# Expert down products of a Flamingo block: two of three chunks in three fp32r passes, the copies moved between engines

**Profile.** The page is one execution under the profiler, slowest core; times in us unless marked ns, Lnnn a source line. Parts: engine busy times, 40 slices in busy tenths (PEclk is TensorE's granted clock), DMA queues, the critical chain, the costliest instruction groups (busy, mean ns, idle before and its releaser), DMA issues.

```text
span 892.2 us, 15883 instructions
## 1 busy us (share of the span) xinstructions
PE 874.2 (98%) x6704; PEld 722.3 (81%) x6704; DVE 485.9 (54%) x782; ACT 348.2 (39%) x509; POOL 151.2 (17%) x148
## 2 busy tenths in 40 slices
PE   5999999999999999999999999999999999999997
PEld 5978888888888888788999888898898887777655
DVE  6645444455444546884344354646756577775225
ACT  5643333343433334664243310445642555552210
POOL 0023222222322223110100000013004222222110
PEclk9999999999999999999999999999999999999999
DMA  9011010101020103059800000235502699998837
GB/s 350 18 36 36 1 36 1 36 1 36 1 83 2 36 7 114 1 123 287 288 1 1 11 37 1 95 83 199 193 3 94 226 385 365 349 361 290 299 129 259
DMA packets 32167, 108.74 MB, mean 122 GB/s; under 512 B 3906, under 2 KB 5954, under 8 KB 28386
## 3 DMA queue, kind: packets, MB, share of 16 engines
q1 hardware_dynamic: 26562, 89.35, 29.1%
q0 software_dynamic: 4672, 16.82, 5.7%
q10 hardware_dynamic: 864, 1.57, 0.5%
HBM read 89.02 MB, written 18.71 MB: 121 GB/s over the span
## 4 chain that ended last, share of the span: by engine, by line
PE 93%; DVE 3%; DMA 2%; ACT 1%; issue 1%; SPq 0%; DVEq 0%; ACTq 0%; POOLq 0%
PE ps L661 23%; PE ps L662 21%; PE ps L663 21%; PE ps L1186 6%; PE ps L745 3%; PE ps L1172 3%; PE ps L760 2%; PE ps L980 2%; PE ps L979 2%; PE ps L978 2%; PE ps L793 1%; PE ps L732 1%; DMA land_c<-in_ctx 1%; DMA arena<-token_rows 1%; PE ps L1012 1%; PE ps L1148 1%
## 5 line engine op out<-in xcount | busy, mean ns | idle before, releaser
L661 PE MATMUL ps<-arena_r 128*125 128x512 f32 (+2 forms) x544 | 203.8, 375 | 3.6 <-DVE arena_r L1615 3.3
L662 PE MATMUL ps<-arena_r 128*125 128x512 f32 (+2 forms) x544 | 198.3, 365 | 0.0
L663 PE MATMUL ps<-arena_r 128*125 128x512 f32 (+2 forms) x544 | 198.0, 364 | 0.0
L661 PE MATMUL ps<-hT,arena_r 128*128 128x448 f32 (+1 forms) x368 | 136.3, 370 | 0.7 <-DVE hT L1645 0.3
L662 PE MATMUL ps<-hT,arena_r 128*128 128x448 f32 (+1 forms) x368 | 134.9, 367 | 0.0
L663 PE MATMUL ps<-hT,arena_r 128*128 128x448 f32 (+1 forms) x368 | 134.9, 367 | 0.0
L661 PEld LDWEIGHTS ps<-arena_r 128*125 128x125 f32 (+1 forms) x544 | 102.0, 188 | 21.4 <-DVE arena_r L1615 3.7
L663 PEld LDWEIGHTS ps<-arena_r 128*125 128x125 f32 (+1 forms) x544 | 101.9, 187 | 13.8
L662 PEld LDWEIGHTS ps<-arena_r 128*125 128x125 f32 (+1 forms) x544 | 102.1, 188 | 12.2
L1260 ACT ACTIVATE arena<-arena,mbias,mscale 125x448 f32<-125x448 f32 x96 | 66.2, 753 | 99.3 <-DVE arena L1721 99.3
L1721 DVE TENSOR_SCALAR arena<-ps 125x1344 f32<-125x1344 f32 x32 | 49.8, 1556 | 61.4 <-PE ps L745 61.4
(11 more groups left out here) (255 smaller groups left out, 1299.4 us busy)
## 6 DMA issues: line engine op xcount, KB each, us to landing
land_e<-in_e SPq DMA_DIRECT2D x16, 1408.0 KB, 7.9
arena<-in_e SPq DMA_DIRECT2D x21, 512.0 KB, 7.3
sorted_rows<-arena POOLq DMA_DIRECT2D x1, 7453.0 KB, 58.9
arena<-in_e SPq DMA_DIRECT2D x5, 1408.0 KB, 6.5
land_c<-in_ctx SPq DMA_DIRECT2D x8, 752.0 KB, 4.4
arena<-sorted_rows SPq DMA_DIRECT2D x21, 257.0 KB, 10.7
land_w<-in_gu SPq DMA_DIRECT2D x8, 512.0 KB, 16.7
arena<-in_e SPq DMA_DIRECT2D x21, 192.0 KB, 10.3
```

Of the source, the lines that this page charges most:

```text
L661: mm(into, a[0], w[0], start=begins and i == 0, stop=False)
L662: mm(into, a[0], w[1], start=False, stop=False)
L663: last = mm(into, a[1], w[0], start=False, stop=ends and i == len(operands) - 1)
```

**Old kernel.**

| | before |
|---|---|
| median of 3 runs | 891.49 us (890.45 to 891.59) |
| the profiled execution, its own time | 893.92 us |
| its span in the trace | 892.2 us |
| granted TensorE clock | 0.999 |
| busy: TensorE, VectorE, ScalarE, GpSimd | 874.2, 485.9, 348.2, 151.2 us |
| 730 to 740 us: TensorE, VectorE, ScalarE busy | 10.00, 8.01, 4.46 us |
| 730 to 740 us: DMA share, GB/s | 1.04, 390 |
| high half, 128x1408, ScalarE (L1537) | 1.37 us each, 32 of them |
| low half, 128x1408, VectorE (L2083) | 1.62 us each, 32 of them |
| SiLU and high half of the rows, ScalarE (L1549, L1562) | 0.46 and 0.60 us |
| hidden rows and output out of PSUM, VectorE (L2110, L2116) | 0.55 and 0.69 us |

**Reference program.**

```python
scores = jax.nn.softmax(t @ gate_w.T, axis=-1)            # 16 experts
weights, indices = jax.lax.top_k(scores, 2)
for e in range(16):
    w_e = jnp.sum(jnp.where(indices == e, weights, 0.0), axis=-1)
    h = jax.nn.silu(t @ w1[e].T) * (t @ w3[e].T)           # 352 hidden features
    y = y + (h @ w2[e].T) * w_e[:, None]
z = _swiglu(t, sw1, sw3, sw2)                              # shared expert, 704 hidden features
x = x + jnp.tanh(g_ffn[1]) * (y + z)
```

**Patch.** For the fixed tiles the chunks 0 and 1 of the down products run in three passes and chunk 2 stays plain fp32. ScalarE makes the high halves of the down weights (`down_high`, into one buffer) and of the hidden rows (`tile_high`), and takes over the output copy (`out_first`); VectorE makes both low halves (`down_low`, `tile_low`) and gives up the two copies. The halves of the gate and up weights are made one at a time between these. The loads are the same.

```diff
+            def down_first(e):
+                pe.wait_ge(hx_sv, e + 1)
+                if e > 0:
+                    pe.wait_ge(d_sv, e)
+                pe.wait_ge(dn_ld[e % 2], 32 * (e // 2 + 1))
+                z = EI - 2 * P
+                mm(ps[:, 3, :], hmoeT[0:z, 2, :], e2_f[e % NSLOT][1][0:z], start=True, stop=False)
+                pe.wait_ge(e2_low, e + 1)
+                product(ps[:, 3, :], [([half[:, c, :] for half in hmoe_r], (e2_hi[:, c], e2_lo[e % NSLOT][:, c]))
+                                      for c in range(2)], begins=False).then_inc(d_mm, 1)
...
-                down_expert(n - 1)
+                down_first(n - 1)
                 hidden_T(n)
...
+            def down_high(e):
+                act.wait_ge(dn_ld[e % 2], 32 * (e // 2 + 1))
+                if e > 0:
+                    act.wait_ge(d_mm, e)
+                fn(e2_hi, e2_f[e % NSLOT][0], ACT.Copy).then_inc(e2_high, 1)
+
+            def tile_high(e):
+                act.wait_ge(hx_tr, e + 1)
+                fn(hmoe_r[0], ps[:, 7, 0:2 * P].rearrange("p (c t) -> p c t", c=2), ACT.Copy)
+                fn(hmoeT[:, 2, :], ps[:, 7, 2 * P:3 * P], ACT.Copy).then_inc(h_high, 1)
+
+            def out_first(e):
+                act.wait_ge(d_mm, e + 1)
+                if e >= 2:
+                    act.wait_ge(y_st, 16 * (e - 1))
+                fn(yr[e % 2], ps[:, 3, :], ACT.Copy).then_inc(d_sv, 1)
...
-            for n in range(NE - 1):
+            act.wait_ge(y_mm, 3 * NT + BEFORE)
+            for n in range(NE):
                 silu_tile(n)
-                rows_high(n + 1)
+                if n + 1 < NE:
+                    rows_high(n + 1)
+                else:
+                    rows_save(n + 1)
+                    place(n + 2)
                 if n + 2 < NE:
                     expert_high(n + 2)
...
+                down_high(n)
+                tile_high(n)
+                if n + 2 < NE:
+                    expert_high_half(n + 2, 1)
+                if n >= 1:
+                    out_first(n - 1)
...
+            def down_low(e):
+                dve.wait_ge(e2_high, e + 1)
+                v.tensor_tensor(e2_lo[e % NSLOT], e2_f[e % NSLOT][0], e2_hi.bitcast(F32), ALU.subtract
+                                ).then_inc(e2_low, 1)
+
+            def tile_low(e):
+                dve.wait_ge(h_high, MC + 10 + e)
+                v.tensor_tensor(hmoe_r[1], ps[:, 7, 0:2 * P].rearrange("p (c t) -> p c t", c=2),
+                                hmoe_r[0].bitcast(F32), ALU.subtract).then_inc(hx_sv, 1)
...
-                else:
-                    out_first(n - 1)
-                tile_hidden_save(n)
                 if n + 2 < NE:
-                    expert_low(n + 2)
+                    expert_low_half(n + 2, 0)
+                tile_low(n)
+                down_low(n)
+                if n + 2 < NE:
+                    expert_low_half(n + 2, 1)
```

More of the change, by code:

```diff
@@ L249, in flamingo @@
         hmoeT = at(9800, 3, P)
+        hmoe_r = at_r(9800, 2, P), at_r(3968, 2, P)
+        e2_hi = at_r(7808, 2, D)
+        e2_lo = [at_r(A_W[i] + 2816, 2, D) for i in range(NSLOT)]
+        land_d2 = [nc.alloc_sbuf_tensor_at(f"land_d{i}", [P, 3 * D], F32, offset=base + 4 * (A_W[i] + 2816))
+                   for i in range(NSLOT)]
+        e2_f = [(shaped(w[:, 0:2 * D], (2, D)), w[:, 2 * D:3 * D]) for w in land_d2]
         smoe = at(10184, EI)
         xgT = at(47616, KC, P)
-        xgT_r = at_r(47616, KC, P), at_r(31000, KC, P)
+        xgT_r = at_r(47616, KC, P), at_r(30960, KC, P)
         A_XR = 44288
@@ L294, in flamingo @@
         rows_ld = sem("rows_ld")
-        down_ld = sem("down_ld")
+        e2_high = sem("e2_high")
+        e2_low = sem("e2_low")
         w_high = sem("w_high")
@@ L509, in _ @@
             sp.wait_ge(ln_std, 2 * NT)
-            sp.dma_start(bv, rows_in[4 * D:5 * D].partition_broadcast(P)).then_inc(down_ld, 16)
+            sp.dma_start(bv, rows_in[4 * D:5 * D].partition_broadcast(P)).then_inc(bv_ld, 16)
             for m in range(9, MC):
@@ L546, in load_down @@
             def load_down(e):
-                w = A_W[e % NSLOT] + 2816
-                sp.dma_start(at(w, 2, D), e2_in[e, 0:2 * P, :].rearrange("(c p) d -> p c d", p=P)).then_inc(dn_ld[e % 2], 16)
-                sp.dma_start(at(w + 2 * D, D, rows_=EI - 2 * P), e2_in[e, 2 * P:EI, :]).then_inc(dn_ld[e % 2], 16)
+                sp.dma_start(e2_f[e % NSLOT][0], e2_in[e, 0:2 * P, :].rearrange("(c p) d -> p c d", p=P)).then_inc(dn_ld[e % 2], 16)
+                sp.dma_start(e2_f[e % NSLOT][1][0:EI - 2 * P], e2_in[e, 2 * P:EI, :]).then_inc(dn_ld[e % 2], 16)
             load_up(0)
@@ L1178, in down_expert @@
                 pe.wait_ge(hx_sv, n + 1)
-                if isinstance(n, int) and n < NE:
-                    pe.wait_ge(dn_ld[n % 2], 32 * (n // 2 + 1))
-                else:
-                    pe.wait_ge(w_landed, n * 2 + 2)
-                if not (isinstance(n, int) and n == 0):
-                    pe.wait_ge(d_sv, n)
+                pe.wait_ge(w_landed, n * 2 + 2)
+                pe.wait_ge(d_sv, n)
                 for c, z in enumerate(E_CHUNKS):
@@ L1215, in _ @@
             rows_T(NE + 1)
-            down_expert(NE - 1)
+            down_first(NE - 1)
             hidden_T(NE)
@@ L1535, in expert_high, with expert_high_half @@
                     act.wait_ge(scattered, 16 * 2 * NT)
-                for part in e13_part[e]:
-                    fn(part[0], part[2], ACT.Copy).then_inc(w_high, 1)
+                expert_high_half(e, 0)
+            def expert_high_half(e, i):
+                part = e13_part[e][i]
+                fn(part[0], part[2], ACT.Copy).then_inc(w_high, 1)
+            def down_high(e):
[12 more added lines that the diff above has]
+                fn(yr[e % 2], ps[:, 3, :], ACT.Copy).then_inc(d_sv, 1)
             expert_high(0)
+            expert_high_half(0, 1)
             act.wait_ge(tables_set, 1)
@@ L1569, in _ @@
             expert_high(1)
-            for n in range(NE - 1):
+            expert_high_half(1, 1)
+            act.wait_ge(y_mm, 3 * NT + BEFORE)
+            for n in range(NE):
                 silu_tile(n)
-                rows_high(n + 1)
+                if n + 1 < NE:
[3 more added lines that the diff above has]
+                    place(n + 2)
                 if n + 2 < NE:
                     expert_high(n + 2)
-            act.sem_inc(xs_rdy, NE)
-            place(NE)
-            with act.Fori(NE - 1, last2) as n:
+                down_high(n)
[4 more added lines that the diff above has]
+                    out_first(n - 1)
+                if n == NE - 2:
+                    act.sem_inc(xs_rdy, NE)
+                    place(NE)
+            with act.Fori(NE, last2) as n:
                 silu_tile(n)
@@ L1886, in _ @@
                 if m == 3:
-                    dve.wait_ge(down_ld, 16)
+                    dve.wait_ge(bv_ld, 32)
                     v.tensor_scalar(down_s, down_s, tg[:, 2:3], None, ALU.mult).then_inc(rows_set, 1)
@@ L2079, in expert_low, with expert_low_half @@
             def expert_low(e):
-                for i, part in enumerate(e13_part[e]):
-                    dve.wait_ge(w_high, nth("sh2") + 2 * e + i + 1)
-                    v.tensor_tensor(part[1], part[2], part[0].bitcast(F32), ALU.subtract).then_inc(w_low, 1)
+                for i in range(2):
+                    expert_low_half(e, i)
+            def expert_low_half(e, i):
+                part = e13_part[e][i]
+                dve.wait_ge(w_high, nth("sh2") + 2 * e + i + 1)
+                v.tensor_tensor(part[1], part[2], part[0].bitcast(F32), ALU.subtract).then_inc(w_low, 1)
+            def down_low(e):
[6 more added lines that the diff above has]
+                                hmoe_r[0].bitcast(F32), ALU.subtract).then_inc(hx_sv, 1)
             expert_low(0)
```

**After the run.** The edit cost 0.57% of the run time.

The changed kernel takes 896.35 us (median of 5 runs, 894.19 to 900.04) against 891.49 us before: ratio 1.0057, 95% interval 1.0039 to 1.0075, about 5 us slower. The time lies just over the stated range, which ended at 895.5 us. On the chip of the last two experiments the kernel before ran 19 times more: 17 executions took 889.15 to 894.12 us, two took 896.43 and 900.25 us, with a granted clock of 0.997 and 0.994; no trace shows why.

A forecast was written before the change was run, and what follows sets the result against it. TensorE was taken to bound the fixed tiles until about the sixth, then the serial scatters. Its 5.4 us saving alone would give 886 us; with nearly all given back, 0.5 us stayed: 891.0 us, range 886.0 to 895.5.

The forecast's parts named there:

- three passes save 0.17 us for a chunk and 5.4 us in all: Fixed tiles, TensorE: a down-product chunk takes 0.69 instead of 0.86 us; two chunks in 16 tiles save 5.4 us.
- ScalarE and VectorE have room: Fixed tiles: ScalarE holds some 5.9 us and VectorE near 6.3 us of a 6.9 us tile, so both fit.
- the first scatter starts 2.6 us later: Start of the fixed tiles: the output copy stands behind ScalarE's weight halves, delaying the first scatter by about 2.6 us.
- the chain of scatters holds TensorE from about the sixth tile on: Fixed tiles: TensorE leads until about the sixth tile, then is held to the pace of the serial scatters.
- the chain keeps its 8.1 us from scatter to scatter: Fixed tiles: scatters, each waiting for the previous landing, do not get faster; the first twelve started 8.1 us apart before.
- nearly all of the gain is given back and 0.5 us stay: Whole kernel: the pace of the scatters takes back nearly all of the 5.4 us, leaving 0.5 us gained.
- The other side that the prediction named: Fixed tiles: later scatters and ScalarE blocked in order add 4 us, 895 us; slower by over 0.2% had chance 0.30.

The follow-up runs named there:

- the last two experiments: Both in the changed kernel: two scatters of the fixed tiles in flight, 887.60 us; five filler matmuls ahead of the down products of tiles 5 to 12, 895.17 us.

**Why the prediction missed.**

Said: 891.0 us, range 886.0 to 895.5, no clear change. Measured: 896.35 us. The main cause of the slowdown is the serial chain of output scatters. Each is issued after the one before has landed; the changed kernel gives TensorE a period of 6.9 us a tile, the chain one of 8.9 us, and the output copy, which waits for a landing and which the next down products wait for, ties the two together. With the scatter of the fixed tiles cut to 32 of 512 columns the changed kernel took 884.45 us: the chain costs it 896.35 - 884.45 = 11.9 us. The same cut is worth 1.0 us in the kernel before (890.10 against 891.07 us). What TensorE saves is 5.65 us. Together 11.9 - 1.0 - 5.65 = 5.3 us slower (by the unrounded times). This adds up by construction, but for the 891.07 and 891.49 us that the kernel before took in the two sets of runs; 4.9 us were measured in the first set. That a scatter is issued only after the one before has landed, and not its bytes, is the cause: with two scatters in flight, and all bytes moved, the kernel took 887.60 us.

- That three passes save 0.17 us for a chunk and 5.4 us in all: right. The tile went from 7.22 or 7.25 us to 6.90 us, and with the scatters cut in both kernels the change is worth 5.65 us.
- That ScalarE and VectorE have room (5.9 and 6.3 us of work in a tile): right. They were busy 7.8 and 9.1 of 10 us with no gap on TensorE, once no output copy waited for a scatter.
- That the first scatter starts 2.6 us later, as the copy stands behind the weight halves: wrong in size. It started at 725.66 us instead of 724.61 us, 1.05 us later: the copy came 2.4 us later behind the down products, but TensorE began these 1.25 us sooner.
- That the chain of scatters holds TensorE from about the sixth tile on: right. The first gap, 2.48 us, is ahead of the down products of tile 7; five gaps come to 8.7 us.
- That the chain keeps its 8.1 us from scatter to scatter: wrong, and this is the failed step. It was taken from the trace of before as if it were fixed. Scatters 0 to 10 came 8.9 us apart in the profiled execution (the longest of the five), so tile 10 was scattered at 814.65 us, where the kernel before had it at 806.07 us; 8.6 us later, of which only 1.05 us were there at the first scatter. The median landing went from 6.9 to 7.8 us.
- That nearly all of the gain is given back and 0.5 us stay: wrong by this term. With nearly 0.8 us more in each of ten intervals, the 5.4 us were lost and about as much again. The other side that the prediction named (scatters that start later, a ScalarE blocked in order, 895 us) came near the time partly by luck: the later start was 1.05 us of the 8.6 us, the longer intervals were the rest, and with the copy taken off ScalarE the kernel was no quicker (898.79 us).

Why a scatter landed later is shown in part. It depends more on what else is in the queues than on the scatter's own bytes: with a quarter fewer weight bytes, in the kernel before, the median landing fell from 6.9 to 4.0 us; with 32 of 512 columns, and full weight loads, it was 6.1 us there, and in the changed kernel 6.0 in place of 7.8 us. The Trainium skill says, in "DMA: Bandwidth & Descriptors", section "Issuing engines are not separate DMA queues", that DMAs of any issuing engine run on the same 16 engines and interleave; the 4.0 against 6.9 us agree.

It also depends on what TensorE does: with five filler matmuls in each of eight tiles the changed kernel had its scatters 4 to 10 only 7.5 us apart, and without them 9.1 us. More weight traffic does not explain this: between 740 and 800 us the changed kernel moved 20.3 MB and the kernel before 21.4 MB. What the traces do show is that the scatters were issued at another moment. A scatter in the kernel before was issued mostly well behind the issue of the last 1408 KB weight load and ahead of the next, as at 790.62 us between loads at 785.03 and 792.24 us; in the changed kernel mostly close to one, as at 759.84 and 779.21 us beside loads at 760.15 and 778.18 us. In the traces of the kernel before, the changed kernel and the one with filler, take the scatters 0 to 8: 13 were issued between 1.3 us ahead of such a load and 3.1 us behind it, and the next scatter followed 9.0 us later on average; the other 14 were followed after 7.7 us. Of the nine in each kernel 3, 8 and 2 were close to a load. The two bounds were chosen with these figures in view, and no run moved the scatters alone against the loads, so this reading is a possible one and not shown.

It was not a lack of bandwidth: with two scatters in flight, and all bytes moved, the kernel took 887.60 us, and TensorE had no gap in the stage. It was the order, one landing after the other. Nor does moving the copy help: back on VectorE it made the kernel slower still, 898.79 us, with 18.1 us of waits for landings in place of 15.8 us, though there the issue of seven scatters also took 2.4 instead of 1.0 us. And with the copy left late on ScalarE, the kernel with the cut scatter took 884.45 us.

The clock was not in the prediction at all. It fell in three stretches of 10 us, to 0.83 and 0.84 on average, which is 5.0 us of full speed in that execution. Most of it lay in time that the chain took anyway. After the first gap TensorE was back at full speed by 775 us, and the copy for the next tile still waited until 778.53 us. After the second a copy waited for its landing until 795.88 us, and TensorE began the down products that needed it at 796.93 us, with no gap. The last spell, 0.16 x 10 = 1.6 us, had no such wait behind it. So by the trace the clock is a small part of the slowdown. The run with filler matmuls (9.2 us of work more, no gaps, the clock at 1.00, 895.17 us) does not price it, as the scatters were quicker there too; its exact share stays open.

**What to carry to other kernels.**

Beside the bottleneck engine, look for a chain that runs serially on its own clock (issue, land, issue) and compare its period with the engine's new one, not the old one: at 8.1 us against 7.25 us it was already the slower and only lived off slack. Do not take that period as fixed: here it was 8.1 us before, 8.9 us after, and 7.5 us for the tiles in which TensorE was given filler work. A kernel with the suspected wait cut to nearly nothing, before and after, prices both the gain (5.65 us) and the wait (11.9 and 1.0 us) in two runs.

**What the runs showed of the hardware.**

The TensorE clock fell beside gaps of 2.0 to 2.6 us. The TensorE timeline of the changed kernel behind the gap of 2.48 us ahead of 769.91 us, matmuls of 352 columns, a pass each:

```profile
773.37 0.64 PE L667 MATMUL ps<-arena_r 128*128 128x352 f32 x1
...
775.10 0.32 PE L667 MATMUL ps<-arena_r 128*128 128x352 f32 x1
```

A record takes 0.64 us and, once the clock is back, 0.32 us: 1.2 and 2.4 GHz. The slow spell ended by 775 us; TensorE had been busy since 769.91 us. The gaps of 2.00 and 2.56 us had such a spell beside them too, those of 0.64 and 1.03 us had none.

The issue of an indirect DMA on GpSimd was held up by a VectorE subtraction of two SBUF operands that was already under way, and not by one that began after it. In the kernel with the copy on VectorE the subtraction ran from 764.57 to 766.19 us, and the issue from 764.63 to 767.03 us, so it ended 0.84 us behind the subtraction. In the kernel before a scatter began 0.39 us ahead of such a subtraction and took 0.98 us:

```profile
790.62 0.98 POOL L2272 DMA_INDIRECT token_rows<-arena,to_row  x1 [5.68 <-DMA token_rows<-arena,to_row]
```

```profile
791.01 3.15 DVE L2083 TENSOR_TENSOR arena_r<-land_e,arena_r 128x1408 fp32r<-128x1408 f32 x2
```

The Trainium skill says, in "SBUF — State Buffer", section "Who interferes with whom", that a VectorE instruction with two SBUF inputs contends with GpSimd instructions that read SBUF; the 2.40 against 0.98 us agree.
